# Eight diagonals in one VectorE operation, and a pack that comes one unit after its pick

### What is the reference?

```python
x = x + gnn(layernorm(x), adj)
y = layernorm(x)
q = (y @ Wq).reshape(b, n, 8, 128) * 128 ** -0.5
s, i = top16_per_half(y @ Wq_pk, pk_keys)          # two halves of 128 keys, per head
w, ind = softmax(top16_of_the_256_sums(s, i))      # 16 rows of a table, per token and head
k = einsum('bnhk,bnhkd->bnhd', w, keys_table[ind + h * 128 * 128])
v = einsum('bnhk,bnhkd->bnhd', w, values_table[ind + h * 128 * 128])
x = x + causal_attention(q, k, v) @ Wo
```

### What does the change do?

VectorE makes all eight diagonals of the next unit in one `tensor_tensor`: the identity, repeated eight times, times the eight weights, each repeated along its row. Both inputs and the output lie in SBUF. ScalarE no longer makes them, and its remaining operations are reordered: the two shares of the late rows are fetched in two places, and the exponential of the candidates goes to the end of a step. Picking runs five units ahead and the scores six; packing stays at four, and stands ahead of the pick in a step.

```diff
-SCORES_AHEAD = 5
+PICK_AHEAD = PREP_AHEAD + 1
+SCORES_AHEAD = PICK_AHEAD + 1
...
-            def make_diags(h, j, first, last):
-                for k in range(first, last):
-                    one = act.activation(diags[:, j, k, :], ident[:, :], ACT.Copy,
-                                         scale=weight[:, h, DVE_ROWS + k:DVE_ROWS + k + 1])
-                if last == PE_ROWS:
-                    one.then_inc(diags_ready, 1)
...
                     if c < UNITS:
-                        act.wait_ge(weights_ready, s + 2)
+                        act.wait_ge(weights_ready, s + 1)
+                        act.sem_inc(act_gate, 1)
                         act.wait_ge(combined, s + RING)
-                        make_diags(hn, jn, 0, 2)
+                        act.sem_inc(act_gate, 1)
+                        fetch_late_rows(b, c, 1)
...
-                        make_diags(hn, jn, 2, 5)
...
-                        fetch_late_rows(b, c)
+                        fetch_late_rows(b, c, 0)
...
-                        candidate_exp(s + PREP_AHEAD)
-                        make_diags(hn, jn, 5, PE_ROWS)
-
...
+                        candidate_exp(s + PICK_AHEAD)
...
+            def make_diags(h, j):
+
+                shape = [P, PE_ROWS, P]
+                v.tensor_tensor(out=diags[:, j, :, :], in0=ident[:, :].unsqueeze(1).to_broadcast(shape),
+                                in1=weight[:, h, DVE_ROWS:TOPK].unsqueeze(2).to_broadcast(shape),
+                                op=ALU.mult).then_inc(diags_ready, 1)
...
                     if c < UNITS:
+                        make_diags((c + 1) % HEADS, (c + 1) % 2)
                         if h == 1:
...
                     if c < UNITS:
-                        pick_halves(s + PREP_AHEAD, (c + PREP_AHEAD) % 2)
-                        pick_sums(s + PREP_AHEAD)
                         pack_and_sort(s + PREP_AHEAD, (c + PREP_AHEAD) % HEADS)
+                        pick_halves(s + PICK_AHEAD, (c + PICK_AHEAD) % 2)
+                        pick_sums(s + PICK_AHEAD)
```

More of the change, by code:

```diff
@@ L423, in candidate_exp, with fetch_late_rows @@
                 act.activation(sum_exp[:, :], cand[:, 0, :], ACT.Exp, bias=neg_best[:, :]).then_inc(exp_ready, 1)
-            def make_diags(h, j, first, last):
-                for k in range(first, last):
-                    one = act.activation(diags[:, j, k, :], ident[:, :], ACT.Copy,
-                                         scale=weight[:, h, DVE_ROWS + k:DVE_ROWS + k + 1])
-                if last == PE_ROWS:
-                    one.then_inc(diags_ready, 1)
-            def fetch_late_rows(b, c):
-                for u in range(UNITS):
[L435 to L439, removed]
+            def fetch_late_rows(b, c, part):
+                first, count = ACT_ROWS[part]
+                for u in range(UNITS):
+                    if u % HEADS in LATE_HEADS and c == max(u - (PREP_AHEAD - 1), 0) + part:
+                        act.wait_ge(late_index_ready, late_count(b * TILES + u // HEADS, u % HEADS))
+                        act.sem_inc(act_gate, 1)
+                        fetch_rows(act, u % HEADS, first, count)
             make_fold()
@@ L457, in _ @@
             copy_scores(1, 1)
-            for u in range(PREP_AHEAD):
+            for u in range(PICK_AHEAD):
                 candidate_exp(u)
@@ L462, in _ @@
                     copy_scores(u + 2, u % 2)
-            make_diags(0, 0, 0, PE_ROWS)
             with act.Fori(0, BATCH) as b:
@@ L468, in _ @@
                     ti, h, j = c // HEADS, c % HEADS, c % 2
-                    hn, jn = (c + 1) % HEADS, (c + 1) % 2
+                    jn = (c + 1) % 2
                     if c < UNITS:
-                        act.wait_ge(weights_ready, s + 2)
+                        act.wait_ge(weights_ready, s + 1)
+                        act.sem_inc(act_gate, 1)
                         act.wait_ge(combined, s + RING)
-                        make_diags(hn, jn, 0, 2)
+                        act.sem_inc(act_gate, 1)
+                        fetch_late_rows(b, c, 1)
                     if c > 0:
@@ L604, in _ @@
                 score(u, u, 0)
-            for u in range(PREP_AHEAD):
-                turn_late_index(0, u)
+                if u >= 2:
+                    pe.wait_ge(scores_ready, u + 1)
+                    turn_late_index(0, u - 2)
+                    if u - 2 in LATE_HEADS:
+                        pe.wait_ge(late_index_ready, late_count(0, u - 2))
             pe.wait_ge(attn_w_in, 32)
@@ L912, in _ @@
                 copy_late_index(0, u)
+            pick_halves(PREP_AHEAD, PREP_AHEAD % 2)
+            pick_sums(PREP_AHEAD)
+            make_diags(0, 0)
             dve.wait_ge(mask_made, 2)
```

### What did one profiled run look like?

How to read it: one execution, slowest core, us unless ns; L and a number is a source line. 1 busy time by engine, 2 the same in 40 slices (tenths; PEclk the granted TensorE clock), 3 DMA queues, 4 the chain that set the end, 5 groups by cost and what they waited for, 6 DMA issues and landing times.

```text
span 10142.7 us, 162963 instructions
## 1 busy us (share of the span) xinstructions
PE 5170.6 (51%) x18398; PEld 3792.0 (37%) x18398; DVE 6526.0 (64%) x31599; ACT 2916.2 (29%) x9670; POOL 7515.6 (74%) x7945
## 2 busy tenths in 40 slices
PE   6554554544555545444455545455455454554555
PEld 3333333333333333333333333333333333333333
DVE  5666666666666666666666666666666666666666
ACT  3232322222222222222222222222222232322222
POOL 2777777777777777777777777777777777777776
PEclk8676776766767677676776767677676676767767
DMA  2333333333333333333333333333333333333333
GB/s 58 111 110 110 110 110 110 110 110 110 110 110 110 111 110 110 110 110 110 110 110 110 110 110 110 110 110 110 110 110 110 110 110 110 110 110 110 110 110 102
DMA packets 476349, 1101.56 MB, mean 109 GB/s; under 512 B 162352, under 2 KB 220336, under 8 KB 475056
## 3 DMA queue, kind: packets, MB, share of 16 engines
q0 software_dynamic: 380928, 1040.70, 35.5%
q1 hardware_dynamic: 73616, 38.31, 1.4%
q10 hardware_dynamic: 20640, 11.58, 0.5%
HBM read 1085.74 MB, written 4.19 MB: 107 GB/s over the span
## 4 chain that ended last, share of the span: by engine, by line
POOL 74%; issue 24%; PE 1%; POOLq 0%; DVE 0%; ACT 0%; DMA 0%; DVEq 0%; ACTq 0%
POOL big L336 74%; PE bank L544 0%; PE bank L571 0%; PE bank L555 0%; POOLq L330 0%; DMA keys_sb<-keys_t 0%; POOLq L333 0%; POOLq L331 0%; PE bank L518 0%; ACT big L384 0%; PE bank L526 0%; DVE h_stats L730 0%; DVE v_store L719 0%; POOLq L327 0%; PE bank L611 0%
## 5 line engine op out<-in xcount | busy, mean ns | idle before, releaser
L336 POOL DMA_INDIRECT big<-table,row_index x7936 | 7514.4, 947 | 2606.5 <-issue 2606.2
L611 PE MATMUL bank<-big,diags 128*128 128x256 f32 x8192 | 3071.5, 539 | 3671.3 <-DMA big<-table,row_index 3549.0
L611 PEld LDWEIGHTS bank<-big,diags 128*128 128x128 f32 x8192 | 2199.1, 283 | 4373.7 <-issue 3467.7
L490 ACT ACTIVATE probs_t<-bank 128x512 f32<-128x512 f32 (+3 forms) x512 | 224.1, 438 | 5396.9 <-PE bank L636 3955.5
L864 DVE SCALAR_TENSOR_TENSOR bank<-big,weight,bank 128x256 f32<-128x256 f32 x3072 | 1505.0, 490 | 107.9
L427 ACT ACTIVATE diags<-ident,weight 128x128 f32<-128x128 f32 x4104 | 1349.5, 391 | 40.1 <-issue 40.1
L819 DVE SCALAR_TENSOR_TENSOR code<-sum_exp,picked 128x54 int32<-128x54 int32 x516 | 113.1, 219 | 1628.3 <-ACT sum_exp L423 1620.0
L652 PE MATMUL bank<-probs_t,v_store 128*128 128x128 f32 x2560 | 448.5, 313 | 396.2 <-ACT probs_t L490 396.1
L652 PEld LDWEIGHTS bank<-probs_t,v_store 128*128 128x128 f32 x2560 | 400.0, 216 | 509.5 <-ACT probs_t L490 492.8
L621 PE MATMUL bank<-k_store,q_t 128*128 128x512 f32 (+3 forms) x1024 | 468.2, 544 | 139.4 <-ACT q_t L506 126.7
L636 PE MATMUL bank<-ident,probs 128*128 128x128 f32 x1280 | 272.9, 318 | 404.5 <-DVE probs L934 404.5
(11 more groups left out here) (124 smaller groups left out, 7775.2 us busy)
## 6 DMA issues: line engine op xcount, KB each, us to landing
big<-table SPq DMA_DIRECT2D x22528, 1.0 KB
big<-table ACTq DMA_DIRECT2D x10240, 1.0 KB
big<-table,row_index POOLq DMA_INDIRECT x7936, 3.7
x_in<-x SPq DMA_DIRECT2D x67, 64.0 KB
v_store<-x SPq DMA_DIRECT2D x16, 256.0 KB, 2.8
out<-result SPq DMA_DIRECT2D x64, 64.0 KB, 1.9
k_store<-adj SPq DMA_DIRECT2D x1, 1024.0 KB, 12.0
diags<-wqpk_t ACTq DMA_DIRECT2D x1, 512.0 KB, 8.5
```

The costliest lines, as they stand in the source:

```text
L336: pool.indirect_dma_start(out=rows[:, h % RING, k, :], out_offset=None, in_=table, in_offset=bass.IndirectOffsetOnAxis(ap=row_index[:, h, ...
L611: mm(ps_kv[:, 0:2 * P], diags[:, c % 2, k, :], rows[:, (c % HEADS) % RING, DVE_ROWS + k, :], start=(k == 0), stop=False)
```

### How fast was the old version?

| | |
|---|---|
| median of 3 runs | 10150.58 us (10149.99 to 10151.39) |
| the profiled execution | 10144.5 us, span 10142.7 us |
| granted TensorE clock, mean | 0.706 of full speed |
| busy: GpSimd / VectorE / TensorE / ScalarE | 74% / 64% / 51% / 29% of the span |
| GpSimd, indirect gathers | 7936, 7514.4 us busy |
| VectorE's idle time ahead of the pack (L819) | 1628.3 us in 516 |

### What did the forecast say?

The prediction took GpSimd's gathers to bound the kernel. Removed ScalarE copies and later packing counted nothing; a mean gather delay of 0.51 us times 512 units added 261 us, giving 10410 us, range 10145 to 10620.

### Did it help?

Run time went up by 2.5%.

The changed kernel took 10404.34 us (10400.49 to 10414.65, 4 runs) against 10150.79 us of the kernel before on the same chip: a ratio of 1.0251, 95% interval 1.0238 to 1.0264. The profiled execution took 10406.07 us, its span is 10403.9 us.

A forecast was written before the change was run, and what follows sets the result against it.

The forecast's parts named there:

- GpSimd paces the kernel: Attention part: 7936 gathers at 0.947 us plus 0.30 us make 9.9 of the 10.14 ms; only gathers' time or number matters.
- ScalarE's eight copies: Removed from ScalarE: eight copies of 391 ns per unit, off the chain, so worth nothing.
- the later packing: Packing on VectorE: moving it later shortens a wait of VectorE, off the chain, so no gain in time.
- The delay: Gathers starting inside VectorE's new operation wait zero to 1.1 us, on average 0.51 us; times 512 units, 261 us.
- the reduce that the prediction took its length from: VectorE reduces: (692 - 292)/384 = 1.04 ns an element, giving 1.1 to 1.2 us for the new 1024-element operation.
- the two widths behind the estimate: VectorE reduces taking 692 and 292 ns, 384 elements apart, used to estimate the new operation at 1.1 to 1.2 us.
- The sum: Average delay of gathers starting inside the new VectorE operation: 1.13 x 1.13 / 2 / 1.25 = 0.51 us.
- the prediction's own row: Gather started at 10015.20 inside VectorE's normalization, which ended about 10015.5; it took 1.17 us, its neighbour 0.94 us.
- the forecast mean of 0.51 us: Average gather delay per 1.25 us period from the new VectorE operation; times 512 units, 261 us.

### Why was the prediction right?

**The main cause.** VectorE's new operation reads both of its inputs from SBUF, and a GpSimd gather that comes to its start during such an operation waits for the operation's end. GpSimd sets the pace without a pause, so each wait goes into the time: the gathers took 264.2 us more in all, the span 261.2 us. With the identity read from PSUM, and everything else of the change in place, the kernel took 10167.3 us, and with that one operation added to the kernel before 10420.2 us; the kernel before took 10166.0 us on the same chip.

**GpSimd paces the kernel (right).** Its gathers and the step between them were 98% of the last chain before and after. The prediction took from this that only a gather's own time counts, and so gave ScalarE's eight copies and the later packing no value. ScalarE lost 1111.5 us of busy time and VectorE's 1628 us of waiting ahead of the pack went from there, and the kernel with the identity in PSUM, which has both, is no faster than the one before (ratio 1.0000, 0.9990 to 1.0009).

**The delay (right in kind, its terms a little off).** The prediction carried the wait over from a single gather that lost 0.23 us to VectorE's normalization of the probabilities, an operation with one tensor in SBUF, and said so; the runs show it for two inputs. The Trainium skill (SBUF — State Buffer, Who interferes with whom) says that a VectorE instruction with two SBUF inputs contends with a GpSimd instruction that reads SBUF, and that one with a single SBUF input outside the two-port modes doesn't: the trace agrees, 980 ns a gather with two and 950 ns with one from PSUM.

The normalization is thus a case of another kind. Of 93 gathers that started in it in the trace of the kernel before, with more than 0.15 us of it left, 67 were more than 0.02 us longer. Its rows at two widths there are

```profile
L934 DVE TENSOR_SCALAR probs<-probs,prob_rsum 128x512 f32<-128x512 f32 x128 | 64.7, 505 | 4.6
...
L934 DVE TENSOR_SCALAR probs<-probs,prob_rsum 128x128 f32<-128x128 f32 x128 | 38.4, 300 | 4.6
```

which give (505 - 300) / 384 = 0.53 ns an element, half of the 1.04 ns of the reduce that the prediction took its length from; so it may run in one of these two-port modes, but no run tested that. So the step from this row to two inputs was a guess that came true. Two other groups of the same trace held the test:

```profile
L864 DVE SCALAR_TENSOR_TENSOR bank<-big,weight,bank 128x256 f32<-128x256 f32 x3072 | 1505.0, 490 | 107.9
...
L821 DVE SCALAR_TENSOR_TENSOR code<-sum_exp,picked 128x54 int32<-128x54 int32 x516 | 108.8, 211 | 0.0
```

The first reads one tensor from SBUF and one from PSUM: of 866 gathers that started in it with as much left, none was more than 0.02 us longer. The second, with its twin at L819, reads two from SBUF: of 59 gathers 20 were, by up to 0.05 us.

The operation was estimated at 1.1 to 1.2 us and took 1.21; the two widths behind the estimate leave 0.16 us beside the time per element, which would have made 1.23. The sum used 1.13 us of hold and only gathers that start inside. The trace shows a hold until 1.08 us after the operation's start, 0.13 us before its end (the prediction's own row has the like: 0.33 us of the normalization were left, and the gather lost 0.23). That is 1.08 x 1.08 / 2 / 1.25 = 0.47 us per unit if gathers fall evenly, and beside it 24 of 45 gathers were held that start up to 0.15 us ahead of the operation, for some 1.15 us each: 0.15 x 24 / 45 x 1.15 / 1.25 = 0.07 us. Together that is 0.54 us. Counted over the whole trace, the gathers that start inside lost 225 us, 0.44 us per operation, and those just ahead of it 33 us, 0.065: 0.50 us in all, as gathers don't fall evenly and some near the start of the operation go through. So the forecast mean of 0.51 us came out this close by luck, since two misses cancel: the hold was taken a little too long, and the gathers just ahead of the operation were left out.

**What the prediction left open.** It named the start of a gather, its read of the indices, as what waits. That something at the start waits is shown; that it is the read of the indices is not, since no run changed it. That a wait ends with the operation holds for one that stands alone. It does not hold for several that overlap: eight of 128 elements in a row took 10453.5 us, 2.8% more than the kernel before on that chip where the single one cost 2.5%, and eight with a wait after each 10180.8 us against 10141.8 us before, 0.4%. The Trainium skill (SBUF — State Buffer, SBUF: two separate sides) gives the shared pair of ports for the whole instruction to whichever of the two, such a VectorE operation or the GpSimd one, starts first. For the single operation the trace agrees: a gather that starts inside it is longer by 1.08 us minus the time since the operation's start. For a gather it doesn't: operations that start 0.16 us or more into one are no longer than 1.23 us, just as with the identity in PSUM. And among overlapping operations 67 of 144 gathers waited past the end of the one in which they started.

### What carries over to other kernels?

Where GpSimd's indirect gathers set the pace, count each VectorE operation that takes two inputs from SBUF as time that can be taken from them, however idle VectorE is. An estimate from this case is D x D / 2 / T for an operation of length D and a gather every T: with 1.21 and 1.25 us it gives 0.59 us, and 0.50 to 0.515 us were measured. Put one of the inputs into PSUM: here this cost nothing in the operation (1209 against 1211 ns) and took the whole loss back. Where that can't be done, cut the operation and let VectorE come to rest between the parts; parts without a rest were no better than the whole. And work that is taken off engines which don't set the pace, as here off ScalarE, gains nothing by itself.

### What did the runs show that was not expected?

A run of overlapping VectorE operations can keep a gather out to its end: with eight operations of 128 elements behind each other, one gather took 2.66 us where one that is not held takes 0.95. In other units of the same kernel a gather got in after one of the eight, with 0.15 us lost at most.

The wait has a sharp edge. A gather that has run for 0.16 us or more when the operation starts loses nothing; of those that have run for less, about half wait for the whole of it, and the rest go through.

The hold goes both ways. These are two places in the timeline of the changed kernel (start us, length us), GpSimd and the new operation:

```profile
435.33 2.05 POOL L337 DMA_INDIRECT big<-table,row_index  x1 [0.30 <-issue]
435.35 1.20 DVE L851 TENSOR_TENSOR diags<-ident,weight 128x1024 f32<-128x1024 f32 x1
...
7218.99 1.29 DVE L851 TENSOR_TENSOR diags<-ident,weight 128x1024 f32<-128x1024 f32 x1 [3.82 <-issue]
7219.03 0.95 POOL L337 DMA_INDIRECT big<-table,row_index  x1 [0.30 <-issue]
```

In 34 units a gather and the operation start within 0.04 us of each other. In 15 the gather waits, and the operation takes 1.20 to 1.21 us. In 19 the gather goes through, and the operation takes 1.22 to 1.30 us, the longer the later the gather starts. With the identity in PSUM none of 24 such operations took more than 1.23 us. So one of the two waits for the other, and VectorE's wait is under 0.1 us; why the gather gets in first in some units and not in others is not shown.
